# A graph layer's edge tiles regrouped: periods of 38 (ten dense, four chunks of seven gathered) in place of periods of 46

**Trace summary.** How to read it: one execution, slowest core, us unless ns; L and a number is a source line. 1 busy time by engine, 2 the same in 40 slices (tenths; PEclk the granted TensorE clock), 3 DMA queues, 4 the chain that set the end, 5 groups by cost and what they waited for, 6 DMA issues and landing times.

```text
span 1729.1 us, 32963 instructions
## 1 busy us (share of the span) xinstructions
PE 1503.2 (87%) x10382; PEld 1200.8 (69%) x10382; DVE 1104.7 (64%) x4079; ACT 803.5 (46%) x1845; POOL 1289.2 (75%) x1310
## 2 busy tenths in 40 slices
PE   4625999999998898898999899989988998999897
PEld 3514777777777777777777777767777777777676
DVE  6796666666665666666666566666666666666654
ACT  4745444444444444444444444444444444444442
POOL 7766777777777777777777777777777777777773
PEclk8957999999999999999999999999999999999996
DMA  8711222222222222222222222222222222222221
GB/s 225 217 34 35 55 61 58 62 63 58 62 61 60 60 62 59 60 62 58 62 60 61 61 57 62 62 57 61 62 61 59 61 62 59 62 62 62 58 60 40
DMA packets 101554, 115.09 MB, mean 67 GB/s; under 512 B 26566, under 2 KB 80570, under 8 KB 101386
## 3 DMA queue, kind: packets, MB, share of 16 engines
q0 software_dynamic: 41632, 85.35, 19.1%
q1 hardware_dynamic: 59754, 27.67, 5.9%
HBM read 100.10 MB, written 12.82 MB: 65 GB/s over the span
## 4 chain that ended last, share of the span: by engine, by line
POOL 66%; issue 21%; DVE 6%; PE 5%; ACT 1%; DMA 0%; DVEq 0%; SPq 0%; ACTq 0%
POOL gh L476 66%; PE ps L648 1%; PE ps L534 1%; DVE blocks L1061 1%; DVE mem L1100 1%; DVE mem L1096 1%; DVE st L1032 0%; PE ps L624 0%; PE ps L525 0%; DMA gh<-in_src_dram 0%; ACT mem L790 0%; PE ps L508 0%; PE ps L636 0%; PE ps L584 0%; PE ps L598 0%
## 5 line engine op out<-in xcount | busy, mean ns | idle before, releaser
L476 POOL DMA_INDIRECT gh<-messages,idx x1230 | 1216.5, 989 | 390.7 <-issue 381.9
L648 PE MATMUL ps<-mem,blocks 128*120 128x385 bf16 x3528 | 780.8, 328 | 0.0
L803 ACT CAST blocks<-ps 128x600 bf16<-128x600 f32 (+1 forms) x720 | 465.9, 647 | 647.3 <-PE ps L636 641.3
L624 PEld LDWEIGHTS ps<-gh 128*128 128x128 f32 x2602 | 434.6, 191 | 185.7 <-DMA gh<-messages,idx 124.6
L624 PE MATMUL ps<-gh 128*128 128x64 f32 x2602 | 479.0, 266 | 60.6 <-DMA gh<-messages,idx 57.4
L648 PEld LDWEIGHTS ps<-mem,blocks 128*120 128x120 bf16 x3528 | 440.6, 134 | 53.9 <-issue 0.2
L636 PE MATMUL ps<-ones_hot 128*128 128x300 bf16 (+1 forms) x1440 | 302.7, 292 | 104.9 <-DVE ones_hot L1111 61.9
L1111 DVE TENSOR_SCALAR ones_hot<-iota_r,key_high 128x600 bf16<-128x600 f16 (+1 forms) x720 | 269.0, 378 | 14.5 <-PE ps L636 14.3
L636 PEld LDWEIGHTS ps<-ones_hot 128*128 128x128 bf16 x1440 | 128.5, 108 | 138.2 <-DVE ones_hot L1111 100.0
L1132 DVE TENSOR_TENSOR nodes<-nodes,ps 128x64 f32 x217 | 47.8, 220 | 204.5 <-PE ps L624 185.7
L1124 DVE TENSOR_REDUCE hot_sum<-gh 128x64 f32<-128x384 f32 (+1 forms) x217 | 172.6, 796 | 1.4
(11 more groups left out here) (189 smaller groups left out, 1743.3 us busy)
## 6 DMA issues: line engine op xcount, KB each, us to landing
gh<-messages,idx POOLq DMA_INDIRECT x1230, 2.5
nodes<-in_x_dram SPq DMA_DIRECT2D x95, 64.0 KB
out_dram<-nodes SPq DMA_DIRECT2D x95, 64.0 KB
mem<-in_x_dram SPq DMA_DIRECT2D x13, 448.0 KB
messages<-mem SPq DMA_DIRECT2D x12, 448.0 KB, 3.3
mem<-in_x_dram,idx POOLq DMA_INDIRECT x61
messages<-blocks SPq DMA_DIRECT2D x2, 448.0 KB, 3.0
gh<-in_src_dram SPq DMA_DIRECT2D x1, 768.0 KB
```

Of the source, the lines that this page charges most:

```text
L476: return nc.gpsimd.indirect_dma_start(out=gat[:, s % 4, k * D:(k + 1) * D], out_offset=None, in_=table, in_offset=bass.IndirectOffsetOnAxi ...
L624: last = nc.tensor.matmul(psS[s % 2], gat[:, s % 4, k * D:(k + 1) * D], hot[:, s % 4, k, :], start=k == 0, stop=k == n - 1)
L648: last = nc.tensor.matmul(psD, A[:, int(h), hi - HIS[h][0], :], parts[:, hi, 0:3 * D + 1], start=hi == 0, stop=hi == NT - 1)
L803: nc.scalar.copy(A[:, h, 0:2 * n, j * DWIN:(j + 1) * DWIN].rearrange("p (b i) c -> p b i c", b=2), psA[:, :, 0:n * DWIN].rearrange("p b (i ...
```

**Old kernel.**

| what | before |
|---|---|
| median of 3 runs (range) | 1730.86 us (1727.41 to 1733.11) |
| profiled execution, its span | 1730.89 us, 1729.1 us |
| TensorE matmul / weight load busy | 87% / 69% |
| VectorE / ScalarE busy | 64% / 46% |
| GpSimd busy | 75% |
| chain of work that ended last | GpSimd 66%, issue 21%, VectorE 6%, TensorE 5% |

**Reference program.**

```
h   = relu(layernorm(x))                                  # 12500 x 128
msg = relu(h[src] @ W1a.T) @ W1b.T                        # 212500 edges
agg = segment_sum(msg, dst) / max(segment_sum(1, dst), 1)
agg = layer_norm(agg, ln1_g, ln1_b)
fx  = layer_norm(h + (h - agg) * w, ln2_g, ln2_b)
out = x + relu(concat([fx, agg]) @ W2a.T) @ W2b.T
```

**Modification.** The period goes from 46 tiles (10 dense, 6 chunks of 6) to 38 (10 dense, 4 chunks of 7). There are 43 periods instead of 36, hence 430 dense tiles instead of 360, and 1,231 tiles by chunks instead of 1,301. Two chunks (14 tiles) stand ahead of the first period and 13 gathered tiles behind the last; before there were none ahead and 5 behind. The number of tiles made from loaded x goes from 71 to 66. The last period spreads its applies and builds like every other, where it had squeezed them into 20 ticks and held four node tiles back; node tiles at the end now take one of four lanes as these come free. Builds of a half period stand 1.3 ticks apart instead of 1.7.

```diff
-CH = 6
-NCH = 6
+CH = 7
+NCH = 4
+NPRE = 2
+RAWS = 66
...
-    NP = ET // PER
-    REST = ET - NP * PER
-    NS = NP * NCH + 1
+    PRE = NPRE * CH
+    NP = (ET - PRE) // PER
+    REST = ET - PRE - NP * PER
+    NM = NPRE + NP * NCH
+    NS = NM + -(-REST // CH)
     ND = NP * DN
-    NRAW = 2 * NP - 1
+    NRAW = min(RAWS, 2 * NP)
...
-    done = [settled(r * PER) for r in range(NP)]
+    done = [0] + [settled(PRE + r * PER) for r in range(1, NP + 1)]
...
-    T_LAST = TICKS * (NP - 1)
-    start[NT - 4:] = [T_LAST + 27, T_LAST + 29, T_LAST + 38, T_LAST + 42]
-    lane[NT - 4:], turn[NT - 4:] = [2, 3, 0, 1], [1, 1, NT // 2 - 1, NT // 2 - 1]
+    T_LAST = begins(NP)
+    free = [start[t] + 15 for t in range(done[NP - 1] - 2, done[NP - 1])]
+    free = dict(zip((done[NP - 1] % 2, 1 - done[NP - 1] % 2), free)) | {2: T_LAST, 3: T_LAST}
+    after = {}
+    for t in range(done[NP - 1], NT):
+        after[t] = T_LAST + 5
+        if t >= done[NP]:
+            s = next((s for s in range(NM, NS) if settled(chunk_first(s) + chunk_tiles(s)) > t), NS - 1)
+            after[t] = max(after[t], min(T_LAST + CH * (s + 1 - NM), END) - 1)
+        lane[t] = min(free, key=lambda q: (max(free[q], after[t]), -q))
+        start[t] = max(free[lane[t]], after[t], start[t - 1] + 2)
+        free[lane[t]] = start[t] + 15
...
-        build_tick[b] = HALF * half + (1 + int(1.7 * j) if half < 2 * NP - 2 else j)
+        build_tick[b] = PRE + HALF * half + 1 + int(1.3 * j)
...
     def applies_at(p):
-        r, o = min(p // TICKS, NP - 1), p - TICKS * min(p // TICKS, NP - 1)
-        first, n0, n1 = (2, HALF - 2, HALF) if r < NP - 1 else (2, 10, 10)
-        if first <= o < first + n0:
-            i = o - first
-            return r, range(HI * i // n0, HI * (i + 1) // n0)
-        if first + n0 <= o < first + n0 + n1:
-            i = o - first - n0
-            return r, range(HI + (NT - HI) * i // n1, HI + (NT - HI) * (i + 1) // n1)
+        r, o = (p - PRE) // TICKS, (p - PRE) % TICKS
+        if 0 <= r < NP and 2 <= o < HALF:
+            i, n = o - 2, HALF - 2
+            return r, range(HI * i // n, HI * (i + 1) // n)
+        if 0 <= r < NP and o >= HALF:
+            i, n = o - HALF, HALF
+            return r, range(HI + (NT - HI) * i // n, HI + (NT - HI) * (i + 1) // n)
         return r, range(0)
...
     def combine_tick(r):
-        return TICKS * (r + 1) if r < NP - 1 else T_LAST + 23
+        return begins(r + 1)
```

More of the change, by code:

```diff
@@ L53, in gnn_kernel, with chunk_period, begins, raw_of @@
     HIS = ((0, HI), (HI, NT))
-    END = NP * TICKS + REST
-    assert D == P and NT % BATCH == 0 and NB % 2 == 0 and 0 < REST <= CH and TAIL and EB * P >= ET
+    END = PRE + NP * TICKS + REST
+    assert D == P and NT % BATCH == 0 and NB % 2 == 0 and CH < REST <= 2 * CH and TAIL and EB * P >= ET
     assert all((b - a) % 2 == 0 and (b - a) // 2 * DWIN <= 512 for a, b in HIS)
     def chunk_first(s):
-        return s // NCH * PER + DN + s % NCH * CH if s < NP * NCH else NP * PER
-    def chunk_tiles(s):
-        return CH if s < NP * NCH else REST
-    def is_raw(s, k):
-        return s < NP * NCH - 1 and s % (NCH // 2) == NCH // 2 - 1 and k == CH - 1
+        if s < NPRE:
+            return s * CH
+        if s < NM:
+            return PRE + (s - NPRE) // NCH * PER + DN + (s - NPRE) % NCH * CH
+        return PRE + NP * PER + (s - NM) * CH
+    def chunk_tiles(s):
+        return min(CH, ET - chunk_first(s))
+    def chunk_period(s):
+        return max(s - NPRE, 0) // NCH
+    def begins(r):
+        return PRE + TICKS * r
+    def raw_of(s, k):
+        g, last = divmod(s - NPRE, NCH // 2)
+        return g if last == NCH // 2 - 1 and k == CH - 1 and 0 <= g < NRAW else None
+    def raw_tile(g):
+        return PRE + g // 2 * PER + DN + CH * (NCH // 2) * (g % 2 + 1) - 1
     fills, filled = {}, {}
@@ L71, in gnn_kernel @@
         for k in range(chunk_tiles(s)):
-            if not is_raw(s, k):
+            if raw_of(s, k) is None:
                 fills[s % 4, k] = fills.get((s % 4, k), 0) + 1
@@ L85, in settled @@
         return t
-    done = [settled(r * PER) for r in range(NP)]
+    done = [0] + [settled(PRE + r * PER) for r in range(1, NP + 1)]
     origin = [t * P for t in done]
     added, order = {}, 1
[L92 to L97, removed]
+    for s in range(NS):
+        order += 1
+        added["chunk", s] = order
+        if s >= NPRE and (s - NPRE) % NCH == NCH - 1 and s < NM:
@@ L98, in gnn_kernel @@
             order += 1
[L99 to L102, removed]
+            added["dense", chunk_period(s)] = order
             order += 2
-    start, lane, turn = [0] * NT, [t % 2 for t in range(NT)], [t // 2 + 1 for t in range(NT)]
+    start, lane, turn = [0] * NT, [t % 2 for t in range(NT)], [0] * NT
     for r in range(NP - 1):
         fresh = range(done[r], done[r + 1])
+        assert len(fresh) <= 3
         for i, t in enumerate(fresh):
-            start[t] = TICKS * (r + 1) + 5 + i * (10 if len(fresh) > 2 else 15)
@@ L111, in gnn_kernel @@
-    T_LAST = TICKS * (NP - 1)
-    assert done[NP - 1] == NT - 4 and max(b - a for a, b in zip(done, done[1:])) <= 3
-    start[NT - 4:] = [T_LAST + 27, T_LAST + 29, T_LAST + 38, T_LAST + 42]
-    lane[NT - 4:], turn[NT - 4:] = [2, 3, 0, 1], [1, 1, NT // 2 - 1, NT // 2 - 1]
-    TICKS_ALL = start[NT - 1] + 16
+            start[t] = begins(r + 1) + 5 + i * (9 if len(fresh) > 2 else 14)
+    T_LAST = begins(NP)
+    free = [start[t] + 15 for t in range(done[NP - 1] - 2, done[NP - 1])]
+    free = dict(zip((done[NP - 1] % 2, 1 - done[NP - 1] % 2), free)) | {2: T_LAST, 3: T_LAST}
@@ L117, in nodes_at @@
+    before = [None] * NT
+    for t in range(NT):
+        turn[t] = lane[:t + 1].count(lane[t])
+        before[t] = max((i for i in range(t) if lane[i] == lane[t]), default=None)
+        assert before[t] is None or start[t] >= start[before[t]] + 15
+        assert t == 0 or start[t] > start[t - 1]
     def nodes_at(p):
@@ L120, in sums_after @@
     def sums_after(t):
-        if t < NT - 4:
-            r = next(r for r in range(NP) if done[r + 1] > t)
+        r = next((r for r in range(NP) if done[r + 1] > t), NP)
+        if r < NP:
             return added["dense", r], r % 2, origin[r]
-        s = {NT - 4: NCH * (NP - 1) + 3, NT - 3: NCH * (NP - 1) + 3, NT - 2: NS - 2, NT - 1: NS - 1}[t]
-        assert t == NT - 1 or settled(chunk_first(s) + CH) > t
-        return max(added["dense", NP - 1], added["chunk", s]), (NP - 1) % 2, origin[NP - 1]
+        s = next((s for s in range(NM, NS) if settled(chunk_first(s) + chunk_tiles(s)) > t), NS - 1)
+        return added["chunk", s], NP % 2, origin[NP]
     def build_of(b):
@@ L226, in gnn_kernel @@
         base_i = sb("base_i", [1, NP + NS], I32)
-        shift_o = sb("shift_o", [1, NP])
+        shift_o = sb("shift_o", [1, NP + 1])
         idx_first = sb("idx_first", [P, 2, NR0 // 2], I32)
@@ L232, in gnn_kernel @@
         pos = sb("pos", [P, NP])
-        wrow = sb("wrow", [1, DCOL])
         ident = sb("ident", [P, P])
@@ L266, in gnn_kernel @@
         spot = sb("spot", [DCOL, P])
+        wrow = spot[0:1, 0:DCOL]
         drow = e_h[0:1, :].bitcast(I32)
@@ L325, in gnn_kernel @@
         W1aT, W1bT, W2bT, W2fT, W2gT = (w_T[:, i, :] for i in range(5))
-        def raw_tile(g):
-            return g // 2 * PER + DN + CH * (NCH // 2) * (g % 2 + 1) - 1
         block = ctx.enter_context(nc.Block())
@@ L337, in _ @@
                 sp.dma_start(idx_first[:, i, :],
-                             src[0:NR0 // 2 * PER * P].rearrange("(r k p) -> p r k", k=PER, p=P)[:, :, a + i * step],
+                             src[PRE * P:(PRE + NR0 // 2 * PER) * P].rearrange("(r k p) -> p r k", k=PER, p=P)[:, :, a - PRE + i * step],
                              allow_slow_non_contiguous=True).then_inc(first_in, 16)
@@ L412, in _ @@
                 load_tile(1, 1)
[L413 to L423, removed]
+                late = next(t for t in range(NT) if lane[t] > 1)
+                for t in range(NT):
+                    if start[t] + 20 > start[late] and (t == 0 or start[t - 1] + 20 <= start[late]):
+                        sp.wait_ge(applied, 2 * NP)
+                        for i in range(late, NT):
+                            if before[i] is None:
+                                load_tile(i, lane[i], last=i == NT - 1)
                     store_tile(t, lane[t], last=t == NT - 1)
+                    for i in range(t + 1, NT):
+                        if before[i] == t:
+                            load_tile(i, lane[i], last=i == NT - 1)
                 for q in range(4):
-                    sp.wait_ge(res_out[q], 16 * (NT // 2 - 1 if q < 2 else 1))
+                    sp.wait_ge(res_out[q], 16 * lane.count(q))
             with sp.Else():
@@ L549, in _ @@
             pe.wait_ge(dst_set, 1)
-            by_period = key[0:1, 0:NP * PER].rearrange("p (r k) -> p r k", k=PER)
```

(84 more changed lines are left out.)

**After the run.** New time over old: 1.003, so close to no change.

The kernel after takes 1736.59 us (six runs, 1734.42 to 1737.26) against 1730.88 us before: a ratio of 1.003, 95% interval 1.0015 to 1.0044. It is slower by about 0.3%, where 1,668 us was forecast.

The account below looks back on a forecast made before the run. GpSimd's gathers were taken to set the pace, with TensorE almost level after the change. 1,731 us less 83 for gathers, plus 35 taken back, less 15 at the ends gave 1,668 us, range 1,635 to 1,722.

Parts of the forecast that it names:

- Gathers, 83 us less: On GpSimd's path, gathers fall from 1,230 to 1,165: 65 at 1.283 us each, 83 us less.
- What TensorE takes back: TensorE almost level with GpSimd after the change, its slack much spent and its build stalls counting: 35 us added back.
- about 8 us of room: TensorE before the change: an estimated 35.6 us of work in a period of 43.6 us.
- The added work: On TensorE: 686 more applies, 140 more builds, 70 fewer gathered tiles and 41 fewer chunk starts, together 130 us gained.
- Waits for builds: TensorE's stalls for block builds, about 1 us a period, begin to count after the change.
- Ends: 14 gathered tiles ahead spare GpSimd a wait, and the last period is no longer squeezed: about 15 us gained.
- The way to slower that was named: TensorE becomes the limit: additions of about 185 us against roughly 110 idle, about 1,805 us; chance of slower 0.09.

**Why the prediction was wrong.**

The prediction was a sum: 1,731 us, less 83 for 65 gathers fewer on GpSimd, plus 35 that TensorE takes back, less 15 at the two ends, 1,668 us. Measured were 1736.6 us.

The main cause: the change makes TensorE the limit. With nearly all gathers left out, the kernel after still took 1731.05 us, 5.5 us less than its 1736.59. It has 65 gathers fewer, but 686 more applies and 140 more block builds, and these took back what the gathers gave. A period (one round of ten dense tiles) takes 36.2 us after the change, of which TensorE works about 34.2 and waits about 2.0; GpSimd needs 33.9.

- **Gathers, 83 us less: right in size.** With 47 of the 98 applies of each period left out, so that TensorE had room, the kernel after took 1647.6 us, 83.3 less than the kernel before, with GpSimd pacing it again. GpSimd's forecast need, 34 us a period, measured 33.9.
- **What TensorE takes back, forecast at 35 us: the step that failed; measured 1736.6 - 1647.6 = 89 us.** The 35 us were a guess for two engines that come out almost level; no row gave them. Behind the guess stood the reading that TensorE had about 8 us of room in a period of 43.6, from an estimate of 35.6 us of work by steps in dense places. With the gathers left out of the kernel before, a period still took 41.0 us, so the room was 2.6. Of those 41.0, by the steps from one matmul's start to the next, about 37.7 are work, 2.1 more than estimated, and 3.3 are waits ahead of builds, where 1 had been allowed. The same steps over 20 middle periods put the missing work on gathered tiles (6.7 us, estimated 5.8), on nodes and the rest (9.4, estimated 8.5) and on applies (16.7, estimated 16.3); builds were right (5.1, estimated 5.0). So the base was too low. The added work was not: it had been forecast at 130 us, and 36 x 37.7 = 1,357 to 43 x 34.2 = 1,471 us are 114 more. With its waits TensorE's need went from 36 x 41.0 = 1,476 to 43 x 36.2 = 1,557 us, 81 more.
- **A sign of it was in the trace of the kernel before.** TensorE's idle time ahead of gathered tiles there, 59.8 us from 300 to 1650 us or 1.9 us in each of 31 periods, is nearly all waiting for gathers (56.8 us). That is near the 2.6 us of room found afterwards, and far from 8.
- **Waits for builds, forecast at about 1 us a period: about 2.0 measured, and worth more than the time they are listed with.** The change put builds 1.3 ticks apart by whole ticks, so most stand one tick apart, and the next must wait until ScalarE's copy of the last (0.65 us) is out of PSUM, where TensorE leaves its sums: no build of the kernel after starts less than 0.14 us after that copy's end. Placing the builds evenly among the applies, in TensorE's own order alone, brought 1736.6 to 1697.5 us, and 1.4 ticks apart to 1685.5: 51 of the 89 us. Cutting the copy itself short brought 1696.5 us. The same even placing in the kernel before changed nothing (1731.3 us), since GpSimd paced it: TensorE's waits for gathers grew from 54.4 to 75.2 us instead. The prediction had said that such stalls begin to count once the two engines are level; that TensorE would end 2 us a period above GpSimd was not seen.
- **Ends, forecast at 15 us less: about 5 measured.** From the last apply to the end pass 30.4 us instead of 41.1, but the first apply comes 6.0 us later, at 157.2 us, behind the 14 tiles put ahead of it.
- **The way to slower that was named** (TensorE's busy share is real work, so it becomes the limit) had the right mechanism and too high a time, 1,805 us: it priced an apply at its mean share of busy time, 0.22 us, where applies in a row start 0.165 us apart.

The Trainium skill (Perfetto Trace Analysis, Identifying the Most-Contended Engine) says that the busy share of matmuls is not a good measure of how close TensorE is to its limit, and that MFU (the share of the peak arithmetic rate) and the busy share of weight loads are to be used instead. In the kernel before, 900 to 1300 us, matmuls were busy 365.72 us and weight loads 289.98 of 400, 91% and 72%; MFU was not worked out. The run without gathers puts TensorE's real need at 41.0 / 43.6 = 94% with its waits for builds and at 37.7 / 43.6 = 86% without. Of the two busy shares that of the matmuls was the nearer guide here to what TensorE could still take, and the measurement decides.

The Trainium skill (TensorE: Matmul & The Clock Gate, Wait — 56ns, not 53.3ns?) gives a matmul's start to start at the full clock as its columns at 2.4 GHz plus 2.5 ns; an estimate from that page for 385 columns is 163 ns. The trace agrees: applies in a row start 0.163 us apart (median) in the kernel before and 0.165 in the kernel after, at a granted clock of 1.00. The price of one apply was therefore not what failed.

What stays open: the 38 us between the best placing of the builds (1685.5 us) and the kernel with 47 applies of a period left out (1647.6 us) were not split further. They hold work of TensorE above GpSimd's pace, and some 35 us by which steps between matmul starts still exceed the usual ones from 300 to 1600 us. That the terms measured add up only to within some 5 us is open as well.

**What to carry to other kernels.**

Before moving work from the engine that sets the pace to another, measure the other's room by leaving the first one's work out: one run without gathers said 2.6 us a period where reading steps in dense places had said 8. When two engines come out level, short waits on buffers that were hidden begin to count, and they are best looked for start to start, since drawn ends of matmuls cover them. A hand-over between engines through a single buffer wants its users evenly spaced: moving builds between applies was worth 39 us with no work removed, and 51 us with the spacing widened from 1.3 to 1.4 ticks.

**What was not expected of the hardware.**

The list of waits shows about half of what ScalarE's copy costs. Cutting that copy short made builds start 39.9 us sooner over the whole run; only 17.9 us of this stood ahead of builds that the trace shows as waiting for the copy, and 21.0 us ahead of builds for which it names no releaser, as the drawn end of the matmul before covers all or most of the gap. And a queue that is worked off in order can lose by being earlier: issuing VectorE's one-hots at the start of a tick instead of its end raised its waits ahead of one-hots from 58.9 to 217.5 us from 300 to 1600 us, and the time from 1736.6 to 1775.5 us.
